# A two-layer network on one core: its second mixture of experts computed for the chosen rows only

## The chip, the cores and the metric

The program runs on one core of a Trainium2 chip. The metric is the device time of one execution in microseconds (us). The core has five engines with a queue of their own each: TensorE (PE: matrix products and transposes; its weight loads are listed as PEld), VectorE (DVE), ScalarE (ACT), GpSimd (POOL) and SyncE (SP, which here only issues DMAs). They meet through semaphores.

## The reference

The input is x, 4 batches of 512 tokens of 256 numbers, in float32. With T = 2048 tokens in all:

```
layer 0:  xn = layernorm(x)
          h  = rmsnorm(xn);  q, k, v = h@w_q, h@w_k, h@w_v       16 query heads, 4 kv heads of 16
          x1 = xn + softmax(causal(rope(q) rope(k)^T / 4)) v @ w_o
          hm = rmsnorm(x1) * moe_norm_w
          p  = softmax(hm @ gate_w)                              8 experts
          the 2 largest of p, divided by their sum -> weights
          a  = x1 + sum over the 2 of weight * (silu(hm@w1[e]) * (hm@w3[e])) @ w2[e]      256 -> 128 -> 256
          f  = the same kind of sum over 3 of 7 experts and a shared one on xn            256 -> 256 -> 256
          x  = x + a + f
layer 1:  layernorm, linear attention (relu features, 8 heads of 32), projection;
          ternary FFN 256 -> 1024 -> 256 with relu squared, rmsnorm; residuals
```

Matrix products keep float32 accuracy: each factor is split into a high part (fp32r) and the low rest, and three products (high high, high low, low high) are added in PSUM. This is `three` (L419; its matmul is L424, the line under which most TensorE rows stand).

## The kernel before, in words

One program order is written out by hand for all engines. Each engine walks the same list of steps and issues its own share of each; a step that is not an engine's is passed over. Semaphores are counters that rise through the whole run.

**Front.** x is loaded, normalised, transposed (`xTh`, `xTl`: high and low part, columns are tokens) and routed for the FFN experts (`dve_route(0)`).

**Attention bodies**, one per batch. `BODY1` (built in `layer1_body`, L112) is the list: projections (`qkv`), rotary embedding on VectorE and POOL (`rope`), splitting into bf16 parts, transposes (`kt`, `qt`), scores and their maxima (`p1`, the longest phase), a bias by DMA (`nt`), exponentials (`p2`), values (`av`), transposes (`ot`, `ao`), output projection (`wo`), norm (`norm`). Between them stand 48 FFN steps (`x`); `PLACES` (L108) says how many go where. Each is a part of the FFN experts: in one body two of the 8 experts run over all four batches, four chunks of 512 tokens: `pe_up` L477 (gate and linear product), `act_silu`, `dve_product` L527, `act_hi` L520, `pool_lo` L533 (low part of the hidden values, on POOL), `pe_down` L494, `dve_add` L545, which multiplies by the token's weight and adds into `acc`.

**MoE stage.** When all four bodies are done, `pe_front(pe, 1)` transposes hm of all 2048 tokens, the router's logits are made (L690), `dve_route(dve, 1)` (L732) ranks them, and all 8 experts are computed for all tokens; a token's weight is 0 for six of them. 32 steps per pair of experts, four turns (L1060, L1237, L1452). Weights are loaded one expert at a time (384 KB) and split on ACT (L784) and POOL (L788). Beside it VectorE makes the ternary weights of layer 1 in four quarters (L1254 to L1266), TensorE transposes them (`pe_ternary`), and ACT and POOL split layer 1's projection weights. SP issues layer 1's weights (`wq2` 1 MB, `traw` 2 MB) at the start of this stage. At its end, batch 0 is normalised for layer 1 (statistics L609, rstd on POOL L1004, L620, transposes L632).

**Layer 1** (in the names: layer 2), one pass of `LAYER2` per batch: statistics and normalisation of the next batch, `kv`, `q`, attention, and eight hidden blocks: product (L1529), ACT, VectorE (L1281, L1285), POOL squares each block and adds it to a sum (L1098, L1100), `y` (L1550), projection, and the end (`sum`, `fin`), whose scale POOL computes (L1102). POOL also adds the projection's bias to `acc` (L1086). Results go to DRAM per batch.

## Time and profile before

| | |
|---|---|
| median of 3 runs | 841.72 us (841.41 to 843.37) |
| profiled execution | 839.94 us, span 838.2 us |
| mean granted TensorE clock | 0.997 of full speed |
| attention bodies | about 125 us each, the last ends at 533 |
| MoE stage | from 533 to 693 |
| layer 2 | from 693, about 35 us per batch |

One execution is shown by the hardware profiler. A row of a group of instructions has its line in the kernel, engine, operation, what is written and read, its shape (partitions x elements) and count, then the busy time in us, the mean of one in ns, and the idle time of the engine just before. "x6" on a chain row says that six instructions follow one another there. Matmuls overlap, so the mean of one is longer than the distance from one to the next; the chain of waits has the distance. DMA-issuing instructions and register loads do not count as busy.

### The profile page before, as it was taken

The numbers are of one execution on the slowest core, as the hardware profiler recorded it, in microseconds if no ns is written. First come the engines' busy times: TensorE is split into PE (matmuls) and PEld (weight loads), VectorE is DVE, ScalarE is ACT, GpSimd is POOL, SyncE is SP. The second block draws the span as 40 slices with busy tenths as digits, with TensorE's granted clock in tenths as the row PEclk, the third lists the DMA queues.
The fourth block names the chain that finished last, engine by engine and source line by source line (L and its number), as shares of the span: only waits on it lengthen the run. The fifth ranks groups of instructions, "written<-read, shape, count | busy, mean of one in ns | idle before, by whom it ended". The sixth has DMA issues, their size and how long they took to land.

```text
span 838.2 us, 13596 instructions
## 1 busy us (share of the span) xinstructions
PE 772.2 (92%) x5208; PEld 608.4 (73%) x5208; DVE 559.3 (67%) x1099; ACT 372.8 (44%) x680; POOL 365.3 (44%) x304
## 2 busy tenths in 40 slices
PE   4799999999999999999989999789999989999996
PEld 2577763878763878863878863568888878888886
DVE  7676860686861586851596851759768687776846
ACT  4353239343248443248443247444434435353442
POOL 6353134263234262234262224125545436576756
PEclk9999999999999999999999999999999999999999
DMA  5101010001010001010000000230001000000000
GB/s 185 38 1 38 1 41 1 2 0 39 1 41 1 2 0 39 1 41 1 1 1 2 1 22 1 77 118 20 20 20 37 2 1 1 20 7 26 1 26 25
DMA packets 9135, 18.94 MB, mean 23 GB/s; under 512 B 1840, under 2 KB 6512, under 8 KB 8816
## 3 DMA queue, kind: packets, MB, share of 16 engines
q1 hardware_dynamic: 8064, 17.21, 6.1%
q8 instruction: 41, 0.67, 0.3%
q10 hardware_dynamic: 1008, 0.88, 0.3%
q14 instruction: 22, 0.18, 0.1%
HBM read 15.79 MB, written 2.10 MB: 21 GB/s over the span
## 4 chain that ended last, share of the span: by engine, by line
PE 70%; DVE 15%; ACT 6%; issue 6%; DMA 2%; POOL 1%; SPq 1%; DVEq 0%; POOLq 0%; ACTq 0%
PE PS L424 45%; PE PS L1419 5%; PE PS L1388 4%; PE PS L1409 3%; PE PS L1550 2%; PE PS L1529 2%; PE PS L1386 2%; PE PS L1373 2%; DVE hid_t L527 1%; ACT union L918 1%; DVE acc L545 1%; DVE hl L1285 1%; DVE xn L620 1%; DVE rt L1147 1%; DMA qT<-negT 1%
## 5 line engine op out<-in xcount | busy, mean ns | idle before, releaser
L533 POOL TENSOR_TENSOR hid_l<-hid_t,hid_h 128x512 fp32r<-128x512 f32 x96 | 131.7, 1372 | 282.2 <-ACT hid_h L520 282.0
L424 PE MATMUL PS<-xTh,Wh 128*128 128x512 f32 x384 | 163.9, 427 | 7.1 <-DVE hid_t L527 5.4
L424 PE MATMUL PS<-xTh,Wl 128*128 128x512 f32 x384 | 152.6, 397 | 0.0
L424 PE MATMUL PS<-xTl,Wh 128*128 128x512 f32 x384 | 152.0, 396 | 0.0
L520 ACT ACTIVATE hid_h<-hid_t 128x512 fp32r<-128x512 f32 x96 | 60.6, 631 | 175.8 <-DVE hid_t L527 132.0
L545 DVE SCALAR_TENSOR_TENSOR acc<-PS,comb,acc 128x256 f32<-128x256 f32 x256 | 108.6, 476 | 24.7 <-PE PS L424 24.0
L424 PE MATMUL PS<-Wh,hid_h 128*128 128x256 f32 x384 | 114.3, 298 | 2.9 <-POOL hid_l L533 2.9
L527 DVE TENSOR_TENSOR hid_t<-hid_t,PS 128x512 f32<-128x512 f32 x96 | 65.7, 685 | 75.0 <-PE PS L424 74.1
L1185 DVE TENSOR_REDUCE mx<-PS 128x1 f32<-128x384 f32 (+3 forms) x176 | 104.2, 636 | 9.8 <-PE PS L1388 9.5
L514 ACT ACTIVATE hid_t<-PS 128x512 f32<-128x512 f32 x96 | 57.0, 594 | 119.7 <-PE PS L424 119.6
L424 PE MATMUL PS<-Wl,hid_h 128*128 128x256 f32 x384 | 109.0, 284 | 0.0
L424 PE MATMUL PS<-Wh,hid_l 128*128 128x256 f32 x384 | 108.6, 283 | 0.0
L424 PEld LDWEIGHTS PS<-xTh,Wh 128*128 128x128 f32 x384 | 72.6, 189 | 22.8 <-DVE hid_t L527 9.1
L424 PEld LDWEIGHTS PS<-xTh,Wl 128*128 128x128 f32 x384 | 72.6, 189 | 17.1
L424 PEld LDWEIGHTS PS<-xTl,Wh 128*128 128x128 f32 x384 | 72.9, 190 | 11.5
L424 PEld LDWEIGHTS PS<-Wh,hid_h 128*128 128x128 f32 x384 | 73.4, 191 | 9.6 <-POOL hid_l L533 4.6
L424 PEld LDWEIGHTS PS<-Wl,hid_h 128*128 128x128 f32 x384 | 73.5, 191 | 2.7
L424 PEld LDWEIGHTS PS<-Wh,hid_l 128*128 128x128 f32 x384 | 73.7, 192 | 0.0
L918 ACT ACTIVATE union<-PS 128x512 f32<-128x512 f32 (+1 forms) x144 | 67.2, 577 | 10.2 <-PE PS L1409 10.2
L1198 DVE COPY oTs<-PS 128x512 f32<-128x512 f32 x16 | 11.1, 692 | 74.5 <-PE PS L1419 74.5
L1388 PE MATMUL PS<-kT,qT 96*128 96x128 bf16 (+3 forms) x256 | 59.1, 300 | 0.0
L1052 POOL TENSOR_SCALAR_AFFINE_SELECT union<-union 128x512 f32<-128x512 f32 x48 | 30.5, 635 | 56.2 <-ACT union L918 56.0
(224 smaller groups left out, 1516.4 us busy)
## 6 DMA issues: line engine op xcount, KB each, us to landing
wraw<-w_ffn_dram SPq DMA_DIRECT2D x8, 768.0 KB, 4.5
wraw<-w_moe_dram SPq DMA_DIRECT2D x8, 384.0 KB, 3.1
acc<-x_dram SPq DMA_DIRECT2D x4, 512.0 KB, 6.8
traw<-w_tern_dram SPq DMA_DIRECT2D x1, 2048.0 KB, 9.3
out_dram<-yout SPq DMA_DIRECT2D x4, 512.0 KB, 2.9
wq<-w_qkv_dram SPq DMA_DIRECT2D x1, 1024.0 KB, 4.7
union<-w_qkv_dram ACTq DMA_DIRECT2D x1, 384.0 KB, 6.6
union<-w_o_dram ACTq DMA_DIRECT2D x1, 256.0 KB, 7.1
```

Source lines behind the costliest of these rows:

```text
L424: ins = eng.matmul(psum, lhs, rhs, start=first and n == 0, stop=last and n == 3 * len(pairs) - 1)
L514: eng.activation(hid_t[h % 2][:, :], g[h % len(g)][:, :], ACT.Silu).then_inc(s["silu"], 1)
L520: eng.activation(hid_h[n % 2][m][:, :], hid_t[h % 2][:, :], ACT.Copy).then_inc(s["hi_done"], 1)
L527: eng.tensor_tensor(hid_t[h % 2][:, :], hid_t[h % 2][:, :], u[h % len(u)][:, :], ALU.mult)\
L533: eng.tensor_tensor(hid_l[n % 2][m][:, :], hid_t[h % 2][:, :], hid_h[n % 2][m][:, :].bitcast(F32), ALU.subtract).then_inc(s["lo_done"], 1)
L545: ins = eng.scalar_tensor_tensor(out=acc[:, t, :], in0=bank[:, ti * D:(ti + 1) * D], scalar=w, in1=acc[:, t, :], op0=ALU.mult, op1=ALU.add)
L918: emptied(act.activation(PT[kb][:, heads[0]:heads[-1] + 1, :], bank[:, 0:len(heads) * w].rearrange("p (j q) -> p j q", q=w), ACT.Exp, scal ...
L1052: pool.affine_select(out=diag, in_=diag, compare_op=ALU.is_ge, fill=0.0, base=0, pattern=[[0, REP], [1, P]], channel_multiplier=-1).then_i ...
L1185: emptied(dve.tensor_reduce(mx[:, t, h:h + len(heads)], bank[:, 0:len(heads) * w].rearrange("p (j q) -> p j q", q=w), AX.X, ALU.max), RING ...
L1388: ins = pe.matmul(bank[:, c:c + (t + 1) * P], qT[0:ROWS, REP * g + j, t * P:(t + 1) * P], kT[0:ROWS, g, 0:(t + 1) * P], start=False, stop= ...
L1409: ins = pe.matmul(bank[:, n * w:(n + 1) * w], kT[0:AUG, g, kb * P:(kb + 1) * P], qT[0:AUG, REP * g + j, kb * P:L], start=True, stop=True)
L1419: ins = pe.matmul(OACC[32 * j:32 * j + 32, kb * P:L], vaug[:, kb, g, :], PT[kb][:, j, :], start=kb == 0, stop=kb == NT - 1, tile_position= ...
```

## The change

The FFN experts stay as they are, but for their places in the list. The dense MoE stage is replaced.

Batch 0 to 2's hm (now multiplied by the norm's weight when it is written) is routed in the body of the next batch, batch 3's in the new stage: transposes, logits (`lg`), ranks (`rt`, with `rk`: how many tokens before this one chose the same expert, by products with a triangle of ones), and from all batches of a group a place for each token and choice in a table of rows in DRAM (`pos`). Group 0 is batches 0 to 2 (24 blocks would hold its 3072 rows; it has 32, since each expert's rows begin at a new block of 128), group 1 is batch 3 (16 blocks). POOL writes hm's rows to their places with indirect DMAs (`sc`), 24 in the score phase of the last body, 8 in the MoE stage. The table is zero-filled by two DMAs in the first body.

All 8 experts' weights are loaded at once in the last body and split by ACT and POOL behind its last `av` (steps `mw`). The new stage walks over 24 pairs of blocks, one turn each: T (rows loaded by SP, four transposes, split), U (for each block its expert's offset is loaded into a TensorE register from `blk_i`, six products with the weights at this address), H (transposes of the hidden rows), D (products with the down weights), each one turn behind the one before. ACT copies the result out and SP stores it to a second table. POOL gathers each token's two rows back (`pool_gather`: batches 0 and 1 in the stage, 2 and 3 in layer 2's first two batches, one gather ahead of each hidden block), and VectorE adds them to `acc` with their weights (`dve_combine`, 8 operations per batch). SBUF is laid out anew; loops' register indices become constants.

```diff
-PLACES = dict(w2=32, start=1, qkv=1, rope=4, split0=5, split1=3, qt=(2, 5, 7), p1=(1, 3, 5, 7, 9),
+PLACES = dict(w2=32, start=1, qkv=1, rope=4, split0=6, split1=5, qt=(2, 5, 7), p1=(1, 3, 6, 9),
+UNIT = 4 * HM + D
+TOP = 2
+EARLY = B - 1
+GROUPS = [(EARLY * L * TOP // P + NE, EARLY * L // P), (L * TOP // P + NE, L // P)]
+BLOCKS = sum(n for n, _ in GROUPS)
+PAIRS = BLOCKS // 2
+PAIRS_EARLY = GROUPS[0][0] // 2
+YS, XSB = 3, 3
+SENT_AT = {4 + (i * 17) // 10: i for i in range(TOP * NT * EARLY)}
...
+        if n in SENT_AT:
+            body.append(("sc", SENT_AT[n]))
...
     body += [("av", s) for s in range(HQ - AV_LAG, HQ)]
+    body += [("mw", e) for e in (0, 1)]
     experts(PLACES["ot"])
     for t in range(NT):
         body.append(("ot", t))
+    body += [("mw", e) for e in (2, 3)]
     experts(PLACES["ao"])
     body += [("ao", k) for k in range(DK)]
+    body.append(("mw", 4))
     experts(PLACES["wo"])
     body += [("wo", t) for t in range(NT // 2)]
+    body += [("mw", e) for e in (5, 6, 7)]
...
+ROUTE_AT = {2: [("mt", 0)], 3: [("mt", 1)], 4: [("lg", 0), ("rt", 0)], 5: [("rt", 1), ("rt", 2)],
+            6: [("rt", 3), ("rt", 4), ("rk", 0)], 7: [("rt", 5), ("pos", 1)],
+            **{8 + i: [("sc", 2 * i), ("sc", 2 * i + 1)] for i in range(NT)}}
+TERN_AT = {0: ("tb", "wq"), 1: ("ab",), 2: ("sg", "t1", "t2"), 3: ("t3", "t4")}
+def moe_stage():
+    stage = []
+    for i in range(PAIRS + 3):
+        stage += [(name, i - n) for n, name in enumerate(("T", "U", "H", "D")) if 0 <= i - n < PAIRS]
+        stage += ROUTE_AT.get(i, [])
+        if 4 <= i < 4 + 4 * B:
+            stage += [(name, (i - 4) // 4) for name in TERN_AT[i % 4]]
+        if 20 <= i < 24:
+            stage.append(("tt", i - 20))
+        stage += {24: [("cmb", 0)], 25: [("stats", 0), ("norm", 0)], 26: [("tx", 0), ("tx", 1)]}.get(i, [])
+    return stage
...
+            elif name == "U":
+                if n == 0:
+                    eng.wait_ge(unit_lo, NE)
+                    eng.wait_ge(blk_ready, 1)
+                    eng.wait_ge(XS["silu"], HALVES * B + 1)
...
+                for j in range(2):
+                    c = 2 * n + j
+                    at = expert_at[c] = eng.value_load(blk_i[0:1, c:c + 1], min_val=0, max_val=(NE - 1) * UNIT)
+                    high, low = (v[q].rearrange("p (k c) -> p k c", k=DK) for v in (xh, xl))
+                    tok = slice(j * P, j * P + P)
+                    ins = three(eng, GU_BANKS[q][:, j * D:(j + 1) * D],
+                                [(high[:, k, tok], low[:, k, tok], unit_h[:, bass.ds(at + k * 2 * HM, 2 * HM)],
+                                  unit_l[:, bass.ds(at + k * 2 * HM, 2 * HM)]) for k in range(DK)])
+                ins.then_inc(gu_full, 1)
...
+            eng.indirect_dma_start(out=gath[:, gather_place(b, i), :], out_offset=None,
+                                   in_=y_sort[int(b >= EARLY)],
+                                   in_offset=bass.IndirectOffsetOnAxis(ap=pos_i[:, k, NT * b + t:NT * b + t + 1],
+                                                                       axis=0))\
+               .then_inc(gath_in[gather_place(b, i)], 16)
...
+            sp.wait_ge(XS["split"], NE)
+            for n in range(XSB):
+                sp_rows(sp, n)
+            sp.wait_ge(XS["o_full"], 16 * B + O_CREDIT)
             sp.dma_start(wq2[:, :], w_qkv2).then_inc(l2_in, 16)
             sp.dma_start(traw[:, :, :, :].rearrange("p a g c -> p (a g c)"), w_tern).then_inc(l2_in, 16)
+            sp.dma_start(bp2, b_proj2.partition_broadcast(P)).then_inc(l2_in, 16)
+            for i in range(PAIRS + XSB):
+                if i + XSB < PAIRS:
+                    sp_rows(sp, i + XSB)
+                if i >= 3:
+                    sp_keep(sp, i - 3)
...
                 for c in range(HB):
+                    if b < 2:
+                        pool_gather(pool, b + 2, c)
                     block = ht[c % KEEP][:, :]
```

## Rows read from the trace of the kernel before

**Rows 1.** The page: busy us, share of the span and instructions of each engine.

```profile
PE 772.2 (92%) x5208; PEld 608.4 (73%) x5208; DVE 559.3 (67%) x1099; ACT 372.8 (44%) x680; POOL 365.3 (44%) x304
```

**Rows 2.** Four stretches: length, busy PE, PEld, DVE, ACT, POOL, granted clock, DMA.

```profile
281.00:405.90 124.90, 118.77 (x860) 88.64 (x860) 76.94 (x141) 59.18 (x111) 47.25 (x42) 1.00 0.05 14
...
533.20:566.00 32.80, 25.67 (x140) 19.04 (x138) 22.69 (x35) 14.55 (x23) 8.71 (x5) 1.00 0.33 125
...
600.00:640.00 40.00, 40.00 (x227) 34.87 (x226) 30.74 (x61) 16.15 (x26) 19.25 (x14) 1.00 0.07 21
...
732.00:767.00 35.00, 33.19 (x213) 29.45 (x212) 26.43 (x62) 14.83 (x30) 24.51 (x18) 1.00 0.05 16
```

**Rows 3.** Chain of waits, last body to layer 2: start, us, what.

```profile
522.62 2.12 PE PS L1428 x16
...
528.69 4.55 PE PS L424 x36
...
564.91 0.30 DVE comb L771
...
565.98 113.34 PE PS L424 x630
...
680.10 0.98 issue
...
682.77 1.42 DVE st L609 x4
...
684.88 1.02 POOL rstd L1004
...
688.40 1.06 PE PS L632 x8
...
692.53 5.08 PE PS L424 x24
```

**Rows 4.** Groups by line and shape: count, busy us, mean ns, idle before.

```profile
L788 POOL TENSOR_TENSOR Wl<-wraw,Wh 128x768 fp32r<-128x768 f32 x8 | 15.3, 1906 | 7.3 <-ACT Wh L784 7.3
...
L728 DVE TENSOR_TENSOR xTl<-PS,xTh 128x512 fp32r<-128x512 f32 x16 | 10.4, 683 | 0.0
...
L1266 DVE TENSOR_TENSOR tb<-tb,tscb 128x1024 bf16<-128x1024 bf16 x4 | 8.0, 1998 | 0.0
...
L1204 DVE TENSOR_TENSOR ao<-PS,rden 128x256 f32<-128x256 f32 x16 | 6.8, 425 | 0.6
...
L1262 DVE TENSOR_TENSOR tone<-tone,tth 128x1024 bf16<-128x1024 bf16 x4 | 6.3, 1568 | 0.0
...
L1254 DVE TENSOR_REDUCE tabs<-tb 128x16 f32<-128x1024 bf16 x4 | 4.9, 1213 | 0.0
```

**Rows 5.** Chain of waits, second batch of layer 2.

```profile
740.94 1.85 PE PS L1502 x16
...
760.24 1.42 PE PS L424 x12
```

**Rows 6.** POOL in time order, end of the last body.

```profile
534.30 1.98 POOL L1056 TENSOR_TENSOR r<-ve,halves 128x4 f32<-128x4 f32 x1 [13.00 <-DVE ve L1220]
```

**Rows 7.** DMA issues: KB each, us from issue to landing.

```profile
traw<-w_tern_dram SPq DMA_DIRECT2D x1, 2048.0 KB, 9.3
```

**Rows 8.** Same columns, score phase of the last body.

```profile
444.00:491.00 47.00, 46.79 (x334) 37.66 (x333) 37.88 (x71) 12.04 (x18) 9.64 (x8) 1.00 0.00 1
```

**Rows 9.** POOL in time order, second batch of layer 2.

```profile
737.62 1.49 POOL L1098 TENSOR_TENSOR h<-ht 128x512 f32<-128x512 f32 x1
...
741.95 1.42 POOL L1098 TENSOR_TENSOR h<-ht 128x512 f32<-128x512 f32 x1 [1.47 <-DVE ht L1281]
...
752.81 1.42 POOL L1098 TENSOR_TENSOR h<-ht 128x512 f32<-128x512 f32 x1 [1.56 <-DVE ht L1281]
...
759.94 1.62 POOL L1100 TENSOR_TENSOR h2sum<-h2sum,h 128x512 f32<-128x512 f32 x1
```

**Rows 10.** Tile xn, one line: ns as min/median/max.

```profile
L620 DVE TENSOR_SCALAR xn<-acc,mv,rstd x32: 399/408/2383, 8.9 to 776.1; 128x256 f32<-128x256 f32 x32
```

More of the change, by code:

```diff
@@ L125, in layer1_body @@
     body.append(("rope", 0))
-    experts(PLACES["rope"])
-    body.append(("split", 0))
-    experts(PLACES["split0"])
+    experts(1)
+    body.append(("mt", 0))
+    experts(1)
+    body.append(("mt", 1))
+    experts(PLACES["rope"] - 2)
+    body.append(("split", 0))
+    experts(1)
+    body.append(("lg", 0))
+    experts(PLACES["split0"] - 2)
+    body.append(("rt", 0))
+    experts(1)
     body.append(("w", 1))
     body.append(("split", 1))
-    experts(PLACES["split1"])
+    experts(1)
+    body.append(("rt", 1))
+    experts(1)
+    body.append(("rt", 2))
+    experts(PLACES["split1"] - 2)
     body.append(("wl", 3))
@@ L560, in expert_step @@
+        def expert_step(k, who, eng, b, last=False):
+            n, s = divmod(k + 6, 6)
+            if n == 8 and last:
                 todo = {0: [("lo", 15)], 1: [], 2: [("down", 7, 0)], 3: [("add", 7, 0)], 4: [],
@@ L597, in bodies, with hm_parts, token_tiles, pe_consts @@
                 yield b, b == B - 1
+        def hm_parts(b):
+            return hmT if b < EARLY else hmT_late
+        def token_tiles(b):
+            return slice(NT * b, NT * b + NT)
+        def pe_consts(eng):
+            eng.wait_ge(consts_ready, 1)
+            for k in range(DK):
+                eng.transpose(OACC[:, k * P:(k + 1) * P], scratch[:, D + k * P:D + (k + 1) * P], idf[:, :])
+            eng.matmul(OACC[:, D:D + BLOCKS], ones_b[:, :], tri_b[:, 0:BLOCKS], start=True, stop=True)\
+               .then_inc(consts_full, 1)
@@ new lines, in dve_hm, with pe_gates @@
+        def dve_hm(eng, b, k):
+            eng.wait_ge(mt_hi, DK * b + k + 1)
+            high, low = (v[:, k, :] for v in hm_parts(b))
+            eng.tensor_tensor(low, OACC[:, :], high.bitcast(F32), ALU.subtract).then_inc(mt_done, 1)
+        def pe_gates(eng, b):
+            eng.wait_ge(mt_done, DK * (b + 1))
+            eng.wait_ge(gates_set, 2)
+            high, low = hm_parts(b)
+            for t in range(NT):
+                tok = slice(t * P, t * P + P)
+                ins = three(eng, OACC[:, 8 * t:8 * t + 8], [(high[:, k, tok], low[:, k, tok], gh[1][:, k, :],
+                                                             gl[1][:, k, :]) for k in range(DK)])
+            ins.then_inc(lg_full, 1)
@@ new lines, in pe_rank @@
+        def pe_rank(eng, b):
+            eng.wait_ge(picked, b + 1)
+            for t in range(NT):
+                out = OACC[:, 64 + 8 * t:72 + 8 * t]
+                earlier = [mask_b[:, NT * b + i, :] for i in range(t)] + ([run[:, b, :]] if 0 < b < EARLY else [])
+                ins = eng.matmul(out, tri_b[:, :], mask_b[:, NT * b + t, :], start=True, stop=not earlier)
+                for n, counted in enumerate(earlier):
+                    ins = eng.matmul(out, ones_b[:, :], counted, start=False, stop=n == len(earlier) - 1)
+            if b >= EARLY - 1:
+                ins = eng.matmul(OACC[:, 96:104], ones_b[:, :], run[:, b + 1, :], start=True, stop=True)
+            ins.then_inc(rank_full, 1)
@@ new lines, in dve_combine @@
+        def dve_combine(eng, b, link):
+            for k in range(TOP):
+                for t in range(NT):
+                    i, n = gather_place(b, TOP * t + k), NT * b + t
+                    eng.wait_ge(gath_in[i], 16 * (b // 2 + 1))
+                    ins = eng.scalar_tensor_tensor(out=acc[:, n, :], in0=gath[:, i, :], scalar=wsel[:, k, n:n + 1],
+                                                   in1=acc[:, n, :], op0=ALU.mult, op1=ALU.add)
+                link(ins)
+            eng.sem_inc(combined, 1)
```

1026 lines of the change are left out of this document (638 added, 388 removed).

## The prediction

> **What bounds the kernel now.** I read the engine totals first: TensorE is busy 92% of the span [rows 1]. The table by stretches then shows where it is not: an attention body leaves it 6.1 of 124.9 us, the start of the dense MoE stage 7.1 of 32.8, the steady MoE loop nothing (40.00 of 40.00, VectorE at 30.74), a batch of layer 2 1.8 of 35.0, all at granted clock 1.00, which is 2.4 GHz [rows 2]. Third, the chain of waits says the same of the stage that the change replaces: it enters from the last projections and FFN products of the attention bodies (528.69 + 4.55 = 533.24), spends 113.34 us in one unbroken run of products, and leaves through statistics, normalisation and transposes; the first 6 of the 24 products at 692.53 are the last expert's (6 x 0.12 = 0.7), so layer 2's own begin at 693.2 [rows 3]. The MoE stage is therefore 693.2 - 533.2 = 160.0 us, nearly all TensorE.
>
> **The change, part by part.**
>
> *The MoE stage.* Per block pair (2 x 128 rows) TensorE has 18 products of 256 columns at 1.42/12 = 0.118 us [rows 5] and 6 transposes at 1.06/8 = 0.13 us [rows 3]: 2.13 + 0.80 = 2.93 us. VectorE has one low part of 512 columns (0.683) and two operations of 256 columns (0.425 each) [rows 4]: 1.53 us. There are 24 pairs.
>
> The stage can't start its first product when the bodies end. All eight experts' low parts are split by POOL, 8 x 1.906 us [rows 4], and the buffer is free only when the attention's last accumulation is done, just before the output transposes at 522.62 [rows 3]. POOL is idle 13.00 us there [rows 6], which hides most of it; with one FFN low part between them I get 522.6 + 15.2 + 1.4 = 539.2, that is 6.0 us of waiting. Queued behind these splits on POOL is the reciprocal root of batch 3's norm (1.98 us [rows 6]), which the loop needs only in its third turn.
>
> Turns 0 to 3 are TensorE's: the first product group (12 x 0.118 = 1.4), then two turns with four transposes of batch 3 more, 2 x (2.93 + 0.53) = 6.9. In turns 4 to 7 VectorE takes over: batch 3's routing and placing are 37 small operations at 0.30 [rows 3], and 0.4 for those with 256 elements, 11.5 us; one quarter of the ternary weights costs 1.213 + 1.568 + 1.998 [rows 4] + two products for which I take 0.68, the price of the 512-column row, + 0.6 = 6.7; four pairs 6.1. Together 24.3 us, where TensorE has 4 x 2.93 + some 3.7. Turns 8 to 19 hold three more quarters: VectorE 3 x (6.7 + 6.1) = 38.4 against TensorE's 12 x 2.93 = 35.2; I take 39. Turns 20 to 23 are TensorE's with eight ternary transposes each, 4 x (2.93 + 0.46) = 13.6, and the last product group adds 1.4. Sum 86.6. The 3 MB of layer 2's weights are issued ahead of the fourth pair's rows on the same SP queue; 2 MB land in 9.3 us [rows 7], so these rows come some 2.5 us late. The last product group then ends at 539.2 + 89.1 = 628.3.
>
> Behind it: product 0.8, eight multiply-adds of the gathered rows at 0.42 (the 256-column price) 3.3, statistics to the end of the transposes as now (682.77 to 689.46, 6.7 us [rows 3]), high and low parts 2.0: 12.8, so layer 2 starts at 641.1. In the kernel before the last experts' products hide the end of that chain; here nothing is left to do that. The gathers of batch 0 must be there by about 629; pair 15's result is out near 610 (539.2 + 2.5 + 1.4 + 6.9 + 24.3 + 11 turns of 3.25), stored some 3 later, which leaves 16 us for eight of them. The stage becomes 641.1 - 533.2 = 107.9 us: **-52.1 us**.
>
> *Register addresses.* Two register loads per pair stand on TensorE's queue ahead of their products. No row shows one. From below they cost nothing, since in turns 4 to 19 TensorE has slack (12 us by the sums above) and products already issued run on; from above, the longest unexplained stop in the chain is 0.98 us [rows 3], 48 x 0.98 = 47. I take **+2**, near the lower end, because the only stretch where TensorE has no cover is turns 0 to 3 and 20 to 23, 16 loads.
> The Trainium skill ("DMA: Bandwidth & Descriptors", Latency and other measured facts) gives a tensor_load a floor of about 0.6 us. By it the 48 would be 29 us if nothing hid them, an estimate; no run here shows it.
>
> *The attention bodies.* Batches 0 to 2 are routed in the next body. TensorE gets 8 transposes (1.06), 24 products of 8 columns, which I price like the narrow ones of 136 columns at 1.85/16 = 0.116 [rows 5], 2.8, and some 0.8 for ranks: 4.6 us. VectorE gets about 23 operations of 0.30 and two of 0.683, 8.3 us, beside 48 idle [rows 2]. Three bodies have it: with waits inside one order for all engines I let 4.3 stay of each. Moving four FFN steps from the score phase, where TensorE is busy 46.79 of 47.00 [rows 8], into the splitting phase, where its idle time lies, gives back about 2 once, in the body without routing. **+11**; bounds -2 (the 6.1 us idle absorb all) and +23 (VectorE's 8.3 lie on the path in all three, less 2).
>
> *Scatters.* 24 in the last score phase, on POOL, which is busy 9.64 of 47.00 us there [rows 8]. No row shows a POOL-issued DMA; a POOL instruction on four elements per partition took 1.02 us [rows 3], one with the same few elements 1.98 [rows 6]. I take 1.05: 25 us more, it fits; low parts queued behind cost **+1**. Bounds 0, and +10 at 1.98 (57 us of work in 47).
>
> *Layer 2.* In batches 0 and 1 POOL gathers ahead of each of eight squares. From its first square to its last add POOL now takes 737.62 to 761.56 and waits at two places for 1.47 and 1.56 us, which is most of its waiting there [rows 9]. Eight gathers are 8.4 us; the first lies before the chain, some 2.4 in those waits: +5 in each batch, since POOL's sum ends the batch. VectorE has the eight multiply-adds more (3.3 us ahead of the statistics, 26.43 busy of 35.0 [rows 2]); in batch 2 these alone cost 2.5, half hidden in the others. **+12**; bounds +5 (gathers of 0.4) and +22 (1.98).
> Against it speaks a row: a normalisation of 256 columns takes 408 ns at the median, 2383 at most [rows 10], so VectorE and POOL do stop each other. The Trainium skill ("SBUF — State Buffer", SBUF: two separate sides) says that descriptors of a POOL-issued DMA can't be written while VectorE holds the shared port, and gives 3.1 us in place of 0.62. By it the gathers would stand at or above my upper bound.
>
> **The sum**: -52.1 + 2 + 11 + 1 + 12 = -26 against the profiled execution's 839.94 (span 838.2 and 1.7 around it): 813.9. The runs' median, 841.72, lies 1.8 above that execution, so I add 1.7 throughout: **815.5 us**.
>
> **The rivals.**
> A. *TensorE's register loads decide.* Place: ahead of every pair's products; price: up to 0.98 us each. 47 us less the 12 of slack is +35 instead of +2: 815.5 + 33 = 848. It turns the change into a loss from 0.83 us a load on: 28 us gained without my 2, and 12 hidden, over 48. For: two serial loads and addresses computed per product. Against: work queued ahead can cover them, and VectorE bounds two thirds of the turns.
> B. *POOL becomes the bound* with 1.98 us per scatter and gather: scatters +9, gathers of batch 0 past their 16 us by nothing, batch 1's and layer 2 +10, low parts held in the loop's neighbours +4: 838 to 840, about as before. For: the row on the normalisation above. The Trainium skill's port rule cited there would make this case. Against: POOL idles over half of all stretches but layer 2.
> C. *The bodies absorb the routing* and a gather costs 0.4: bodies -2, layer 2 +5, scatters 0, loads 0: -52 + 3 = 797 with the 1.7. For: 6.1 us idle per body. Against: one written order for all engines, in which a late operation delays the next.
> That the dense work stays is no rival: the number of blocks is fixed at 48, whatever the router picks.
>
> **How the numbers follow.** Forecast 0.52, A 0.13, B 0.13, C 0.17, and 0.05 for bodies near their upper bound (about 828). Within 0.3% (2.5 us) is what a measurement of this kernel can't tell from no change. Faster: 0.52 + 0.17 + 0.05 and a third of B, 0.78; same 0.04; slower 0.18 (A, the rest of B). The range reaches from C to A's middle: 797 to 845; the forecast's own is 803 to 829.
>
> **What would show it.** Layer 2's first product near 652 (641 and the bodies' 11); turns of about 2.9 us with TensorE busy at the loop's ends, some 6 us in turns 4 to 7 and 3.2 to 3.3 after; a wait for POOL's splits near 6 us at the first register-addressed product; bodies of 129 us; layer 2 batches of 40 for the first two. Wrong, if TensorE stands idle ahead of each pair with VectorE idle too (A), if POOL is busy without a break in the last score phase or in layer 2 (B), or if bodies keep 125 us (C).

## The result, and the profile after

The changed kernel takes 867.93 us (median of 4 runs, 866.22 to 870.7) against 841.62 of the kernel before in the same jobs: a ratio of 1.0311 (95% interval 1.0281 to 1.0341). It is 3.1% slower; forecast was 815.5, with a range of 797 to 845. The page after, its engine totals and the granted clock in 40 slices:

```profile
PE 745.3 (86%) x5137; PEld 594.6 (69%) x5137; DVE 552.1 (64%) x1154; ACT 385.2 (44%) x720; POOL 381.6 (44%) x337
...
PEclk9989999989999999999999999986799969999998
```

TensorE is busy 27 us less than in [rows 1] and the span is 28.1 us longer, so its idle time grew from 66 to 121 us. And the granted clock, 9 in every slice before, now falls in the first body, on the way into the MoE loop (8, 6, 7) and at layer 2's start (6); its mean went from 0.997 to 0.948.

The stretches of [rows 2] after (length; busy PE, PEld, DVE, ACT, POOL; clock; DMA): the third body, the way from the last body to the MoE loop, the gap ahead of layer 2, and its first batch; then two stretches of the loop, turns 4 to 7 and 8 to 19:

```profile
301.10:437.20 136.10, 125.68 (x907) 95.37 (x906) 84.00 (x164) 63.12 (x116) 46.64 (x42) 0.97 0.04 13
581.00:593.50 12.50, 1.61 (x15) 1.38 (x13) 5.78 (x13) 5.36 (x10) 7.30 (x4) 0.66 0.83 305
...
690.00:708.00 18.00, 10.48 (x56) 8.70 (x54) 10.97 (x31) 5.54 (x10) 6.59 (x10) 0.71 0.29 93
712.00:747.60 35.60, 31.49 (x204) 27.81 (x203) 25.28 (x52) 13.53 (x26) 31.90 (x26) 1.00 0.11 31
```

```profile
603.10:625.60 22.50, 18.22 (x134) 17.99 (x132) 14.80 (x42) 12.60 (x23) 1.29 (x1) 0.78 0.29 95
625.60:673.30 47.70, 39.27 (x291) 36.14 (x290) 33.31 (x69) 28.15 (x57) 12.72 (x12) 0.96 0.49 154
```

A body lasts 136.1 us, and TensorE idles 10.4 of them, not 6.1. For 12.5 us ahead of the loop it does next to nothing. In turns 8 to 19 of the loop it idles 8.4 of 47.7 us, where the dense loop left none, and VectorE 14.4: neither is full. TensorE's waits in this stretch (line, what it waited for, us in total, times, longest) add up to these 8.4:

```profile
PE PS L533 <- DVE wo_h L984: 3.3, 1, 3.3
PE PS L533 <- DVE wo_l L984: 2.5, 2, 1.4
PE PS L533 <- issue: 2.5, 10, 0.5
```

The first two are low parts of a pair's rows on VectorE. In layer 2 POOL is busy 31.90 of 35.60, it was 24.51 of 35.00.

Three stretches make up the span; their marks are the last residual sum of the attention bodies (VectorE, at 531.85 and 580.35) and layer 2's first product (693.18 and 705.41):

| stretch | before | after | measured | predicted |
|---|---|---|---|---|
| bodies, to the last residual sum | 531.9 | 580.4 | +48.5 | +12 (routing 11, scatters 1) |
| from there to layer 2 | 161.3 | 125.1 | -36.2 | -50 (-52.1, loads +2) |
| layer 2 | 145.0 | 160.9 | +15.9 | +12 |

Most of the miss is in the bodies. Each has four parts: from its first projection's copy to the first score maximum (pre), the score phase, from there to the residual sum (behind), and the step to the next body. Before, they take 34.8, 40.6, 44, 5.4 us (the first body's pre 33.9, the last one's behind 42.0). After: pre 43.8, 49.4, 49.4, 50.4; score phase 35.5 (34.5 in the last); behind 44.4, and 51.5 in the last; step 6.8. So all is lost in the stretch ahead of the scores, and behind them in the last body. The second body there, in windows:

```profile
176.00:180.00 4.00, 3.34 (x23) 2.72 (x21) 3.89 (x3) 1.83 (x3) 3.92 (x3) 1.00 0.00 0
180.00:184.00 4.00, 1.13 (x5) 1.16 (x6) 3.47 (x5) 0.01 (x1) 3.25 (x2) 0.78 0.00 0
184.00:187.00 3.00, 3.00 (x15) 2.52 (x15) 1.38 (x2) 0.62 (x2) 0.00 (x0) 0.72 0.00 0
187.00:190.00 3.00, 3.00 (x23) 2.74 (x22) 2.20 (x4) 3.00 (x7) 1.31 (x1) 1.00 0.00 0
190.00:195.00 5.00, 5.00 (x30) 4.63 (x30) 2.25 (x3) 1.09 (x2) 0.05 (x1) 0.75 0.00 0
```

TensorE works 1.13 of 4 us from 180 to 184. In that window and the next it is granted 0.78 and 0.72 of its clock, so it runs at 1.2 GHz for a part of them, and once more (0.75) at 190, with no stop right ahead. The chain of waits says why it stopped:

```profile
177.89 2.14 DVE rt L1572
...
180.09 1.95 issue
182.04 0.69 DVE hmT_l L732
...
182.87 1.08 PE PS L722 x4
183.95 14.93 PE PS L533 x78
```

TensorE's second transposes of the routing (L722) wait for the first ones' low part (hmT_l, VectorE), which is queued behind VectorE's rotary operations; TensorE's queue stands still with the FFN products that could run behind it. The first body has no routing, but three small TensorE instructions that make constants wait in the same way for VectorE:

```profile
54.00:57.00 3.00, 0.00 (x0) 0.00 (x0) 2.64 (x5) 1.65 (x5) 0.50 (x1) 0.83 0.00 0
57.00:60.00 3.00, 2.56 (x8) 2.11 (x9) 1.10 (x7) 0.00 (x0) 0.00 (x0) 0.50 0.00 0
```

These windows lie at the end of a stop of 5.74 us (51.71 to 57.45); behind it the clock is 0.50. The end of the last body and the way into the loop, in the chain:

```profile
531.81 1.29 POOL hid_l L629
...
565.43 7.16 POOL unit_l L1222 x4
572.59 1.23 POOL hid_l L629
573.86 6.46 PE PS L533 x36
...
582.79 6.30 POOL unit_l L1222 x3
589.09 1.01 POOL r L1480
590.20 1.67 DVE xn L1653 x4
...
592.47 0.61 DVE wo_l L984
...
593.58 2.93 PE PS L533 x12
```

POOL comes out of its scatters at 531.8, 3 us behind the last score maximum. Then it makes four low parts of experts' weights (7.16 us) before the last FFN low part, for which TensorE's down products wait in front of the output projection. The last three follow late, because ScalarE's high parts for them stand behind its sums of squares of the last body; POOL's own row says that it stood still for 7.20 us:

```profile
582.79 6.30 POOL L1222 TENSOR_TENSOR unit_l<-unit_raw,unit_h 128x768 fp32r<-128x768 f32 x3 [7.20 <-ACT unit_h L1219]
```

Behind these comes the root for batch 3's norm (r), on which VectorE waits for that norm (xn), and behind the norm stands VectorE's first low part of the loop. The 12 products at 593.58 take 2.93 us, 1.42 in [rows 5].

### The profile page after: what moved, and what is told of

Same layout as the page of the kernel before. It is cut to its first block, busy times and chain, and to the rows that moved or that the text cites. A ratio compares the mean times of both kernels' runs of the same rounds, so it can differ in the third digit from the quotient of the medians.

```text
span 866.3 us, 14062 instructions
## 1 busy us (share of the span) xinstructions
PE 745.3 (86%) x5137; PEld 594.6 (69%) x5137; DVE 552.1 (64%) x1154; ACT 385.2 (44%) x720; POOL 381.6 (44%) x337
## 3 DMA queue, kind: packets, MB, share of 16 engines
q1 hardware_dynamic: 27184, 36.08, 12.5%
q0 software_dynamic: 3072, 8.39, 3.2%
## 4 chain that ended last, share of the span: by engine, by line
PE 55%; DVE 16%; POOL 14%; issue 8%; ACT 5%; DMA 1%; POOLq 0%; SPq 0%; DVEq 0%; ACTq 0%
PE PS L533 34%; PE PS L1847 5%; PE PS L1835 3%; PE PS L1814 3%; POOL union L1027 3%; POOL x_sort L885 3%; POOL h2sum L1522 2%; POOL h L1520 2%; POOL unit_l L1222 2%; PE PS L1812 1%; DVE hid_t L624 1%; PE PS L1799 1%; POOL hid_l L629 1%; PE PS L1976 1%; DVE rt L1572 1%
## 5 line engine op out<-in xcount | busy, mean ns | idle before, releaser
L629 POOL TENSOR_TENSOR hid_l<-hid_t,hid_h 128x512 fp32r<-128x512 f32 x64 | 85.7, 1341 | 219.0 <-ACT hid_h L619 218.9
L533 PE MATMUL PS<-xTh,Wh 128*128 128x512 f32 x256 | 113.4, 443 | 4.3 <-ACT hid_t L613 4.0
L1610 DVE TENSOR_REDUCE mx<-PS 128x1 f32<-128x384 f32 (+3 forms) x176 | 102.6, 635 | 6.4 <-PE PS L1814 5.4
L533 PE MATMUL PS<-xTh,Wl 128*128 128x512 f32 x256 | 103.2, 403 | 0.0
L533 PE MATMUL PS<-xTl,Wh 128*128 128x512 f32 x256 | 103.1, 403 | 0.0
L624 DVE TENSOR_TENSOR hid_t<-hid_t,PS 128x512 f32<-128x512 f32 x64 | 43.9, 687 | 65.4 <-PE PS L533 64.8
L533 PE MATMUL PS<-Wh,hid_h 128*128 128x256 f32 x256 | 79.8, 312 | 4.9 <-POOL hid_l L629 4.9
L533 PE MATMUL PS<-Wl,hid_h 128*128 128x256 f32 x256 | 74.8, 292 | 0.0
L533 PE MATMUL PS<-Wh,hid_l 128*128 128x256 f32 x256 | 74.6, 291 | 0.0
L638 DVE SCALAR_TENSOR_TENSOR acc<-PS,comb,acc 128x256 f32<-128x256 f32 x128 | 55.7, 478 | 25.8 <-PE PS L533 25.6
L533 PEld LDWEIGHTS PS<-xTh,Wl 128*128 128x128 f32 x256 | 49.5, 194 | 12.4
L533 PEld LDWEIGHTS PS<-Wh,hid_h 128*128 128x128 f32 x256 | 51.5, 201 | 7.3 <-POOL hid_l L629 5.3
L533 PEld LDWEIGHTS PS<-Wl,hid_h 128*128 128x128 f32 x256 | 51.5, 201 | 1.5
L533 PE MATMUL PS<-unit_h,hid_h 128*128 x96 | 33.1, 345 | 21.3 <-DVE wo_l L984 14.9
```

The costliest lines, as they stand in the source:

```text
L533: ins = eng.matmul(psum, lhs, rhs, start=first and n == 0, stop=last and n == 3 * len(pairs) - 1)
L624: eng.tensor_tensor(hid_t[h % 2][:, :], hid_t[h % 2][:, :], LIN[:, :], ALU.mult).then_inc(XS["t_done"], 1)
L629: eng.tensor_tensor(hid_l[n % 2][m][:, :], hid_t[h % 2][:, :], hid_h[n % 2][m][:, :].bitcast(F32), ALU.subtract).then_inc(XS["lo_done"], 1)
L638: ins = eng.scalar_tensor_tensor(out=acc[:, t, :], in0=OUTS[part][:, ti * D:(ti + 1) * D], scalar=comb[0][:, t, 2 * b + q:2 * b + q + 1], ...
L1610: emptied(dve.tensor_reduce(mx[:, t, h:h + len(heads)], bank[:, 0:len(heads) * w].rearrange("p (j q) -> p j q", q=w), AX.X, ALU.max), RING ...
```

## The experiments

Parts in us, from each run's profile (one execution each; the same code varies by up to 3 us in a routed body's pre, as from y1_mtfirst to w1_best in the third, and by up to 4 behind the last one's scores). "Entry" is from the last residual sum to the first register-addressed product, "loop" from that to the last down product.

| kernel | pre of the four bodies | behind, last body | entry | loop | layer 2 | ratio to before |
|---|---|---|---|---|---|---|
| changed | 43.8 49.4 49.4 50.4 | 51.5 | 13.2 | 105.2 | 160.9 | 1.031 |
| x1_consts | 37.8 49.4 49.6 51.7 | 50.1 | 13.2 | 105.2 | 161.5 | 1.025 (1.0225 to 1.0274) |
| x2_places | 40.7 51.7 50.2 51.6 | 48.7 | 13.2 | 105.6 | 161.0 | 1.047 (1.0425 to 1.0507) |
| x3_noindirect | 43.0 50.1 48.1 51.7 | 47.5 | 13.2 | 105.7 | 156.4 | 1.020 (1.0161 to 1.0232) |
| x4_noreg | 44.2 49.6 49.7 50.4 | 51.5 | 12.2 | 97.1 | 161.1 | 1.021 (1.0183 to 1.0233) |
| y1_mtfirst | 37.8 45.5 45.2 49.1 | 50.1 | 13.2 | 105.5 | 160.9 | 1.015 (1.0116 to 1.0188) |
| y2_late | 37.8 43.8 42.2 47.6 | 49.7 | 13.3 | 105.1 | 160.9 | 1.024 (1.0208 to 1.0276) |
| y3_units_hoist | 37.8 49.2 49.3 50.3 | 52.6 | 13.8 | 102.8 | 162.6 | 1.022 (1.0193 to 1.0247) |
| y5_all | 37.8 42.2 43.8 47.8 | 49.4 | 13.7 | 104.2 | 161.4 | 1.019 (1.0159 to 1.0212) |
| z1_entry | 37.8 45.1 47.1 49.2 | 46.6 | 13.1 | 103.9 | 163.9 | 1.008 (1.0063 to 1.0106) |
| z2_tern | 37.8 45.5 46.9 46.2 | 51.6 | 13.3 | 101.9 | 161.8 | 1.010 (1.0064 to 1.0145) |
| z3_l2 | 37.8 45.5 47.1 46.2 | 51.5 | 13.3 | 105.1 | 172.7 | 1.028 (1.0246 to 1.0306) |
| z4_all | 37.8 47.1 45.2 49.1 | 45.1 | 12.2 | 100.7 | 169.5 | 1.015 (1.0117 to 1.0178) |
| w1_best | 37.8 45.5 48.3 47.8 | 48.8 | 7.9 | 100.5 | 160.7 | 0.997 (0.9947 to 0.9987) |
| w2_gathers | 37.8 45.1 46.9 49.1 | 45.1 | 8.0 | 99.8 | 159.0 | 0.996 (0.9941 to 0.9974) |
| w3_nocombine | 44.0 49.5 49.6 50.4 | 51.4 | 13.3 | 105.6 | 147.6 | 1.015 (1.0127 to 1.0170) |

### x1_consts: the first body's stop taken away

```diff
-                    elif name == "lg" and b == 0:
+                    elif name == "rk" and b == 0:
                         pe_consts(pe)
...
+                    elif name == "pos" and b == 0:
+                        dve_consts_kept(dve, link)
```

> The changed kernel with its constants for ranking made without a stop: in the first body TensorE's three small instructions for them stand some 25 us later, behind the seventh transpose group, when VectorE has long made what they need. Theory (TensorE's own queue stops on small routing operations of VectorE, and the clock falls behind the stop): the first body's stretch from the first projection to the first score maximum falls from 43.8 us to 36 to 39, the stop at 53 to 57 us and the stretch at granted clock 0.5 behind it are gone, and the whole is 5 to 8 us faster than the changed kernel (about 861). Rival (the four FFN steps moved out of the score phase are what costs): nothing there, 867 to 868.

862.64 us. The first body's pre falls from 43.8 to 37.8, and nothing else moves by more than the same code does: 6 us of loss were one stop and the clock behind it. Its body, 124.6 us against 123.9 before, is also the control for what the moved FFN steps cost, together with the constants that are still made in it: 0.7 us.

### x2_places: the FFN steps back where they were

```diff
-PLACES = dict(..., split0=6, split1=5, qt=(2, 5, 7), p1=(1, 3, 6, 9),
+PLACES = dict(..., split0=5, split1=3, qt=(2, 5, 7), p1=(1, 3, 5, 7, 9),
```

> The changed kernel with the FFN steps at the places they had before (5 and 3 in the splitting phase, 5 of 11 in the score phase). Theory (stops on routing steps cost, not the moved FFN steps): the score phase takes back its 5.1 us per body, the stretch ahead of it gives up 4 to 6; the sum is within 4 us of the changed kernel, or worse, since fewer FFN steps cover the routing. Rival (moved steps cost 5.5 us in each of four bodies): 20 to 22 us faster, about 847.

881.29 us, 13 slower: beyond "within 4", on the side of "or worse". The score phase takes back its 5.1 us, but the stretch ahead of it, relieved of three FFN steps (some 4.2 us, at the 1.4 by which one step changes the way to the next body, 6.8 to 5.4), is no shorter in the routed bodies (51.7, 50.2, 51.6). It is bound by the routing's waits, and FFN steps there cost nothing. The rival falls.

### x3_noindirect and w3_nocombine: what POOL's DMAs and the combining cost

```diff
-                if name == "sc" and b >= EARLY - 1:
+                if name == "sc" and b >= EARLY:
...
-                    if b < 2:
-                        pool_gather(pool, b + 2, c)
...
-                        dve_combine(dve, b + 1, link)
```

(The last line in w3_nocombine only, which keeps the scatters.)

> Leaves out the 24 scatters of the last body (the first 32 blocks are computed from the zero-filled table) and the 16 gathers in layer 2 (batches 2 and 3 are combined from the rows of batches 0 and 1). Theory (POOL's queue is the way in both places): the last body falls from 143 to about 136 us, as long as the two before it; layer 2 falls from 161 to about 149 us (VectorE's combining stays); 19 us faster together, about 849. Rival (they lie beside other work): under 5 us.

The kernel without these scatters and gathers takes 858.91 us, 9 less, half of what I expected. The last body loses 4.0 us behind its score phase, not 7; layer 2 loses 4.5, not 12. A scatter takes 0.96 us of POOL (indirect DMAs do stand in the rows as busy) and its issue some 0.3 more; its row over the whole run, with minimum, median and maximum in ns:

```profile
L885 POOL DMA_INDIRECT x_sort<-xn,pos_i x32: 956/960/1980, 496.7 to 639.7; - x32
```

> Leaves out of the changed kernel both the gathers of layer 2 and the combining of batches 1 to 3 (their rows lack the mixture's part); scatters and all else stay. With x3_noindirect, which kept the combining, it splits layer 2's 15.9 us. Theory (three causes: gathers on POOL 4.5, combining at the head of each batch on VectorE, a slow clock behind the gap ahead of the first batch): batches of about 38, 35.3, 35.3 and 33.2 us, so combining has 8 to 9 us and the slow clock 2 to 3. Rival (layer 2 is slower for another reason, such as the new places in SBUF): batches stay above 37.

854.31 us. Layer 2's batches are 39.0, 35.2, 35.2 and 33.2 us, and the whole of it is 2.6 longer than before (147.6 against 145.0). So its 15.9 us are 4.5 for gathers, 156.4 - 147.6 = 8.8 for the combining of three batches on VectorE, and 2.6 left, which fits the first batch, where TensorE, after a gap, is granted 0.53 for 7 us and then 1.00 (5.90 us busy at 0.53 are 2.8 lost):

```profile
705.00:712.00 7.00, 5.90 (x15) 4.74 (x16) 2.71 (x11) 1.34 (x5) 5.83 (x9) 0.53 0.20 57
712.00:740.00 28.00, 26.39 (x169) 23.24 (x168) 21.16 (x46) 13.78 (x27) 18.38 (x14) 1.00 0.01 2
```

With the gathers, POOL's queue shows them ahead of each square and add (the changed kernel's first batch in time order, to be held against [rows 9]; two VectorE rows show what ran beside a longer gather and behind the start of a shorter one):

```profile
717.28 1.25 DVE L1708 TENSOR_TENSOR hl<-ht,hh 128x512 fp32r<-128x512 f32 x1
718.13 1.27 POOL L1027 DMA_INDIRECT union<-y_sort,pos_i  x1 [0.16 <-issue]
719.41 1.06 POOL L1520 TENSOR_TENSOR h<-ht 128x512 f32<-128x512 f32 x1
720.54 1.28 POOL L1522 TENSOR_TENSOR h2sum<-h2sum,h 128x512 f32<-128x512 f32 x1
721.97 0.98 POOL L1027 DMA_INDIRECT union<-y_sort,pos_i  x1
722.22 0.67 DVE L1704 TENSOR_TENSOR ht<-ht,PS 128x512 f32<-128x512 f32 x1
```

Layer 2's 16 gathers come in two prices: 1.26 to 1.30 us in the eleven that start while VectorE makes a hidden low part out of two tiles in SBUF (L1708), 0.98 to 1.01 in the five others.

### x4_noreg: no register loads

```diff
-                    at = expert_at[c] = eng.value_load(blk_i[0:1, c:c + 1], min_val=0, max_val=(NE - 1) * UNIT)
+                    at = expert_at[c] = c % NE * UNIT
```

> Leaves out the register loads: each block takes the weights of a constant expert (its number modulo 8) at a fixed address, so TensorE has no register to load or to add. Theory (loads are hidden wherever VectorE sets the turn): the MoE loop, from its first product group to its last, falls from 98.8 us by 2 to 5; turns in which the ternary weights are made stay at 3.2 to 3.9 us; total 863 to 866. Rival A of the prediction (the loads decide): two loads per pair are up to 47 us, the loop falls by 20 us or more, total under 850.

859.99 us; the loop falls by 8.1 us, above my 2 to 5 and far below rival A's 20. (The run takes away the load and the address arithmetic together.) The place: where TensorE has run out of queued work a pair's products come in two groups of 6 with a gap, 0.97 us each (changed kernel, chain),

```profile
644.57 0.97 PE PS L533 x6
645.54 0.20 issue
645.74 0.97 PE PS L533 x6
```

while without loads the same turn has its 12 in one piece:

```profile
646.92 1.69 PE PS L533 x12
```

### y1_mtfirst and y2_late: the routing's place in the order

```diff
-    body.append(("rope", 0))
-    experts(1)
     body.append(("mt", 0))
-    experts(1)
+    body.append(("rope", 0))
+    experts(2)
     body.append(("mt", 1))
```

> The constants' kernel (x1_consts) with one step moved: the first transposes of the routing stand ahead of the rotary embedding in every engine's order, so that their low part is no longer queued behind VectorE's rotary operations. Theory (TensorE stops at the second transposes and then runs at half clock): the 2 us wait at 174 to 176 us in the chain and the stretch of granted clock 0.72 to 0.78 behind it go; the stretch from projection to first score maximum in the three routed bodies falls from 49.4 to 44 to 46 us, the whole by 9 to 16 us against x1_consts (about 850). Rival (the small operations at the end of the stretch, on VectorE, are what sets it): it stays within 2 us of 49.4, whole 859 to 863.

853.23 us, 9.4 less than x1_consts, as the theory has it: 49.4 becomes 45.5, 49.6 becomes 45.2, 51.7 becomes 49.1. In the second body TensorE's wait for hmT_l falls from 3.5 to 0.9 us. One step, put ahead of another in the common order, is worth 9 to 12 us in the seven profiles that have this order there (pre in sum 138.6 to 141.6, 150.7 in x1_consts).

y2_late puts the second and third body's remaining routing into the score phase:

```diff
+LATE_AT = {2: ("rtl", 0), 8: ("rtl", 1), 15: ("rtl", 2), 22: ("rtl", 3), 29: ("rtl", 4), 33: ("rkl", 0), 40: ("rtl", 5)}
```

> As y1_mtfirst, and in the second and third body all routing behind the logits (19 VectorE operations, the exponential, the rank products) is moved into the score phase. Theory (VectorE's small operations delay the k and q transposes' copies): these two stretches fall by 5 to 7 us more, the score phase (VectorE 32.3 of 35.5 us) grows by 1 to 3; 5 to 9 us faster than y1_mtfirst in all. If y1's rival holds, this one takes most of the 12 us per body. Rival (the score phase has no room either): no gain.

861.14 us, 8 slower than y1_mtfirst. The stretch ahead gains 1.7 and 3.0, the score phase grows from 35.5 to 41.9 in both bodies: VectorE was busy 32.3 of 35.5 us there in the changed kernel. The expectation was wrong; its rival holds. By the control of body 0 (37.8), y1_mtfirst has 7 to 11 us of routing per body left ahead of the scores.

### y3_units_hoist, y5_all, z1_entry, w1_best: the way into the loop

```diff
+                    elif name == "mw" and last and k % 2 == 1:
+                        split_unit("dve", dve, k)
...
+                if n + 1 < PAIRS:
+                    load_offsets(eng, n + 1)
```

> x1_consts with two edits in stretches that don't touch. (1) Four of the eight low parts of the experts' weights are made by VectorE instead of POOL. Theory (POOL's eight splits hold the last FFN low part, the root for batch 3's norm, and by it VectorE's first low part of the MoE loop): the last body's tail falls from 50.1 to about 46 us, and the wait from its end to the first register-addressed product from 13.2 to 7 or less. Rival (that wait is for the table's rows from DRAM): it stays at 11 to 13. (2) The two register loads of a pair are issued one turn earlier, behind the previous pair's products. Theory (a load costs because TensorE's queue is empty when it comes): the loop falls from 105.2 by 4 to 8 us, near the 97.1 without loads. Rival (the address arithmetic ahead of every product costs, not the load): by under 2. Whole: 846 to 853.

860.26 us. Neither the entry (13.8) nor the tail (52.6, against 46 expected) fell, so the theory that POOL's splits alone hold them falls; the rival's 11 to 13 came, but its cause, the rows from DRAM, is not in the chain. It goes another way, through batch 3's norm:

```profile
580.81 1.65 DVE acc L638 x4
...
582.61 2.02 POOL r L1490
...
584.72 1.67 DVE xn L1667 x4
...
586.99 0.61 DVE wo_l L994
...
588.76 2.93 PE PS L533 x12
```

VectorE makes that norm (xn) ahead of the loop's first low part (wo_l, the tile's old name). The early loads gain 2.4 of the 8 us here and 0.9 in y5_all, beside y2_late; the rest is not the load's place in the queue (the address arithmetic was not tried by itself).

> All four together: constants without a stop, transposes ahead of the rotary embedding, late routing in two bodies, half of the splits on VectorE, early register loads. The gains lie in different stretches, so the theory adds them: 862.6 less 9 to 16, less 5 to 9, less 8 to 16: 825 to 840, at or below the kernel before. Rival (the clock and the queues give back what one stretch gains): above 845.

857.25 us, where the theory had 825 to 840 and the rival above 845: the late routing and the entry's miss are in it.

z1_entry moves all of POOL's splits behind the last FFN low part with the root between them, and VectorE's first two low parts ahead of the norm:

```diff
+    body += [("ml", e) for e in (0, 1, 2, 3)]
     experts(SLOTS)
     body += [("norm", 0)]
+    body += [("ml", e) for e in (4, 5, 6, 7)]
...
+                        if last:
+                            dve_sorted(dve, "T", 0)
+                            dve_sorted(dve, "T", 1)
                         dve.wait_ge(r2_ready, b + 1)
```

> y1_mtfirst with the entry into the MoE loop changed: POOL makes the experts' low parts behind the last FFN low part, with the root for batch 3's norm in the middle of them; VectorE makes the first two low parts of the loop ahead of batch 3's norm instead of behind it; batch 3's routing comes two turns later. Theory (two queues hold the entry: POOL's splits hold the last FFN product, and VectorE's norm holds the loop's first low part): the last body's stretch behind the score phase falls from 50.1 to 45 to 47 us, and the wait from its end to the first register-addressed product from 13.2 to 8 to 12; 5 to 9 us together, about 846. Rival (the 8 splits of 1.9 us bound the entry wherever they stand): the two together stay at 63 us, and the whole at 852 to 854.

849.68 us. Behind the score phase 46.6 instead of 50.1; the entry stays at 13.1, because now POOL waits for the root's input and makes its last four parts (7.63 us) after it.

w1_best puts seven of them straight behind the FFN low part, the eighth on VectorE, the root last, and adds z2_tern's and y3's loop:

```diff
+    body += [("ml", e) for e in range(7)]
...
+                            split_unit("dve", dve, 7)
```

> What helped, together: constants without a stop, transposes ahead of the rotary embedding, the entry into the loop with seven low parts on POOL straight behind the last FFN low part, the eighth on VectorE and batch 3's root behind them, ternary quarters in turns 8 to 23, early register loads; layer 2 as in the changed kernel. From z4_all's stretches: its 849 us of span less 8.5 in layer 2 and less 4 to 6 at the entry (POOL's splits end at 566 instead of 572): span 834 to 838, some 1% under the kernel before or equal to it. Rival (the entry is not POOL's): 840 to 843, the same as before.

839.55 us, ratio 0.9967 (0.9947 to 0.9987): 0.3% under the kernel before, just clear of the noise, and with 1.7 us off for the span at the upper end of the 834 to 838 expected. The entry is 7.9. POOL's part changed alone (y3_units_hoist), and VectorE's with POOL's last parts still late (z1_entry), each leave it at 13 to 14; VectorE's alone was not run.

### z2_tern, z3_l2, z4_all, w2_gathers: loop and layer 2

```diff
-        if 4 <= i < 4 + 4 * B:
-            stage += [(name, (i - 4) // 4) for name in TERN_AT[i % 4]]
+        if 8 <= i < 8 + 4 * B:
+            stage += [(name, (i - 8) // 4) for name in TERN_AT[i % 4]]
```

> y1_mtfirst with the ternary weights' four quarters in turns 8 to 23 instead of 4 to 19 of the MoE loop, and their transposes in turns 24 to 26 instead of 20 to 23. Theory (VectorE sets turns 4 to 7, where routing and a quarter come together, and leaves slack in turns 20 to 23): the loop falls from 105.5 by 5 to 9 us, and the eight transposes of each turn keep TensorE from standing idle behind it; whole 844 to 848. Rival (turns 4 to 7 wait on the exponential's way over ScalarE, not on VectorE's load): by less than 3.

849.24 us; the loop falls by 3.6, less than the 5 to 9 and above the rival's 3, so the collision of routing and ternary work is part of the loop's excess, not most of it.

> y1_mtfirst with layer 2's list changed: combining, statistics, norm and transposes of the next batch stand some 10 steps later, and POOL's root for it behind the third hidden block. Theory (the 3.3 us of combining at the head of a batch hold VectorE's first hidden product, TensorE stops): the first three batches fall from 42, 42 and 38 us by 2 to 4 each, whole 843 to 848. Rival (POOL's queue with its gathers is the way): the third batch alone falls, by 2 to 3; whole 850 to 852.

864.37 us: layer 2 became 11.8 us longer. Combining at the head of a batch costs 8.8, but 10 steps later (`stats` behind `lo` 1, `norm` behind `o1` 1) it costs more; both branches of the expectation were wrong, and why was not followed up.

> z1_entry, z2_tern and z3_l2 together with the early register loads of y3_units_hoist, on y1_mtfirst. By the theory the gains lie in different stretches and add: 853 less 7, less 7, less 8, less 2: 826 to 836, below the kernel before. Rival (gains in one stretch come back as waits in the next): above 842.

853.52 us, not the 826 to 836 of the theory: the gains don't add, as the rival has it. Without z3_l2's 8.5 it would be near 845.

w2_gathers issues four of batch 2's gathers ahead of layer 2:

```diff
+            for i in range(4):
+                pool_gather(pool, 2, i)
```

> w1_best with four of batch 2's eight gathers issued ahead of layer 2, where POOL waits 5 us for the next batch's statistics. Theory (POOL's queue is the way in layer 2's first batch: a gather of 1.27 us ahead of each hidden block): the first batch falls from 42 by 3 to 5 us. Rival (VectorE's combining is the way there): by less than 1.

837.76 us, ratio 0.9957 (0.9941 to 0.9974), the lowest median of the case, though its interval and w1_best's overlap, and w1_best's lowest run (835.82) is no slower than its own (835.96). Layer 2 falls by 1.7 us, between the theory's 3 to 5 and the rival's 1; the rest of its lead in the profiles lies mostly in the bodies, which are the same code: 18 products behind the last score phase took 4.50 us in w1_best's profile and 3.10 here. Its way into the loop ends on VectorE's part:

```profile
565.94 2.12 DVE unit_l L1230
...
568.19 2.93 PE PS L532 x12
```

## Why the prediction was wrong

**The step that failed is the attention bodies' +11**, which rested on "8.3 us, beside 48 idle" and on TensorE's 4.6 us of added work. Measured, with the scatters and the tail, is +48.5. I priced the added operations, not their places: TensorE issues in order, and a routing step that waits for VectorE holds the FFN products behind it. x1_consts shows 6.0 us for one such stop in a body with no routing at all, y1_mtfirst 10.9 for another in three bodies. Against x1's first body (pre 37.8, 38.7 with the 0.9 by which the later bodies were longer before) y1 keeps 6.8, 6.5 and 10.4 of routing, where I let 4.3 stay. Of the second body's 6.8, TensorE's own routing products are some 3.7 (I had 4.6), and its wait for VectorE's copy of k is 2.1 us, which was 0.4 in x1's first body; the rest is not separated. Behind the last score phase another 9 are lost: scatters 4.0 (x3_noindirect), POOL's splits ahead of the last FFN low part 3.5 to 5 (z1_entry, z4_all); w1_best, the same code as w2_gathers there, had 48.8 once, with those 18 products at the slower price (granted clock 0.64 from 519.9 to 524.6), so a slower clock can be in these 9 as well. The moved FFN steps, which I counted as a gain of 2, gave nothing (0.7 lost). Together 6.0 + 10.9 + 23.7 + 9 = 50, as near to 48.5 as the bodies repeat from run to run. My upper bound for the bodies, +23, was no bound: it had VectorE's added work on the path, but no stop of TensorE's queue.

**The clock is missing in the prediction.** All rows of before that I read had 1.00, and I took that for granted. The trace of before held the warning: ahead of the dense loop TensorE stood still for 3.3 us, and its first products behind that ran at a granted clock of 0.50, which is 1.2 GHz:

```profile
562.70:566.00 3.30, 0.04 (x2) 0.02 (x1) 3.11 (x7) 0.04 (x1) 0.00 (x0) 1.00 0.03 10
566.20:569.60 3.40, 3.40 (x12) 2.81 (x12) 2.77 (x6) 3.40 (x6) 1.34 (x2) 0.50 0.01 2
```

The change makes many stops, and products at 1.2 GHz follow in the first body, in the routed ones, at the loop's first products (2.93 us for 1.42) and in layer 2's first 7 us (2.6 us, w3_nocombine). They don't follow every stop: the stop of 1.6 us behind the last score phase was followed by slow products in w1_best and not in w2_gathers, which are the same code there.

**The MoE stage: -52.1 and +2 for the loads, measured -36.2.** From the last residual sum (531.85 before), 109.2 were predicted and 2 for the loads, 125.1 measured. The entry took 13.2, not 7.3: I wrote that the root for batch 3's norm, queued behind the splits, was needed "only in its third turn". By data that is so; in VectorE's order the norm stands ahead of the loop's first low part, so it was needed at once (y3's chain, w1_best). And my sum had POOL's eight low parts but no wait for ScalarE's high parts, on which POOL stood still for 7.20 us. The loop's way to its last product group took 98.8 us, not 89.1; register loads cost 8.1 (x4_noreg) where I had 2, and the ternary work's place 3.6 (z2_tern); the two overlap. By turns (the 89.1 has 2.5 for late rows beside them): 0 to 3 took 9.6 (8.3 predicted), 4 to 7 took 22.5 (24.3 predicted, small operations at 0.2 to 0.4 as priced), the end 19.1 (15.0), and 8 to 19 took 47.7, not 39. There I took the larger of two sums, VectorE's 38.4 and TensorE's 35.2. VectorE needed less (33.31 busy) and TensorE more (39.27), but in part they come one after the other: the end of batch 3's placing and VectorE's ternary steps stand ahead of the next pair's low part, and TensorE waits for it (3.3 and 2.5 us); another 2.5 us are issue ahead of its products. The tail, 12.8 predicted, took 13.0.

**Layer 2: +12, measured +15.9**, with its parts the wrong way round: gathers 4.5 where I had about 10, combining 8.8 where I had 2.5, clock 2.6 where I had nothing. A gather costs 1.0 to 1.3 us, near my 1.05, so POOL's waits must have hidden more than I allowed; and "half hidden" for VectorE's 3.3 us was wrong, since three batches lose 8.8. That the hidden block's first product stands behind them is my reading of the order, which z3_l2 did not bear out.

**The rivals.** The outcome, slower, was given 0.18, to mechanisms that did not decide it. A (register loads) is worth 8 us, not 35; they cost only where the queue has run dry. The Trainium skill ("DMA: Bandwidth & Descriptors", Latency and other measured facts), with a floor of 0.6 us a load, would have 29 for 48 of them if nothing hid them, an estimate; 8.1 were measured. B (POOL the bound, 838 to 840) names a right place in layer 2 and the last body, but with 8.5 us. The 24 scatters of the score phase show no sign of VectorE beside them: their median is nearly their minimum, 960 against 956 ns, with VectorE busy 32.19 of 34.50 us in that stretch. But nearly all of its work there reads PSUM (L1610, L624, L638), so this is no test of the rule of the Trainium skill ("SBUF — State Buffer", SBUF: two separate sides), by which descriptors can't be written while VectorE holds the shared port. Elsewhere VectorE does show: the longest scatter, 1.98 us, began while VectorE multiplied two tiles in SBUF (a ternary step, from 629.85), and layer 2's gathers have the two prices above. None comes near the 3.1 us that the prediction quotes. C is refuted by the bodies; its 797 was also a slip, for its own terms add up to 839.94 - 52.1 + 3 + 1.7 = 792.5. What happened, waits inside one order, I had named as the reason against C, and given 0.05, for a time of about 828.

## What to carry to other kernels

Idle time of an engine is cover only if the added work stands in its queue where the idle time is: for each step added to a queue that is worked off in order, ask what stands ahead of its producer and what stands behind its consumer. Where an engine's clock falls after a pause, price a stop as the pause and the slow products behind it. And a sound reduction of work (dense 160 us to 125 here) can be lost to routing around it; here it took eight changes of order, and one split of 128 x 768 moved from POOL to VectorE, to bring 868 to 838.

## What the runs showed of the hardware

VectorE's price for the same operation depends on POOL: a low part of 128x768 took 1.96 us while POOL made one too (from 561.33 and 563.31), and 0.95 with POOL idle (VectorE in time order, y3_units_hoist; the other two, 1.97 and 0.96, fall the same way):

```profile
562.01 1.96 DVE L1232 TENSOR_TENSOR unit_l<-unit_raw,unit_h 128x768 fp32r<-128x768 f32 x1 [0.98 <-ACT unit_h L1229]
...
567.17 0.95 DVE L1232 TENSOR_TENSOR unit_l<-unit_raw,unit_h 128x768 fp32r<-128x768 f32 x1
```

POOL's indirect DMA of 128 rows of 1 KB keeps its queue for 0.96 us (median) beside VectorE's work on PSUM, and for 1.26 to 1.98 us where it starts while one of two VectorE operations on two tiles in SBUF runs (L1708, L1681); a scatter's rows land 2.4 us after the issue, a gather's 3.0 (medians). TensorE's register load, with its address arithmetic, costs nothing that the trace shows when its queue is full (at the loop's end, from 681.00, the 12 products of a pair follow one another in 1.42 us, loads included), and about 0.2 us and a slower issue of the next products (0.97 us for six, where 12 in one piece took 1.69) when it has run dry.
